# Layer two reordered: expert assignment and latent projections in one block, the expert tiles ahead of the attention units, row fetch and stores inside the attention

## The chip, the core and the metric

The kernel runs on one core of a Trainium2 chip. The metric is the device time of one execution in microseconds (us). The engines are TensorE (PE; PEld is its weight load), VectorE (DVE), ScalarE (ACT), GpSimd (POOL) and SyncE (SP), which here only issues DMAs and waits.

## What is computed

Two layers over eight sequences of 256 tokens with 128 features. Only the second layer is touched:

```python
xn = layernorm(x)
x = x + latent_attention(xn) + top1_experts(xn)
# latent_attention: 16 heads of 8 features, causal, over keys and values read from a
#   64-wide latent c_kv = xn @ W_dkv.T; the weight products are formed first
# top1_experts: aff = xn @ centroids.T; e = argmax(aff); alpha = sigmoid(aff[e])
h = relu(layernorm(xn; ln_g[e], ln_b[e]) @ w1[e].T + b1[e])
out = alpha * (xn + h @ w2[e].T + b2[e]) + (1 - alpha) * xn
```

So the output of the layer is `x + attention + xn + alpha * (h @ w2 + b2)`. The attention and the experts read the same `xn` and are only added up; neither needs the other.

## The kernel before

The first layer is not touched. The second is a row of blocks; each block has one instruction stream for each engine, and a block begins when every engine has left the one before it. `res` (128 partitions x 16 token tiles x 128) gathers the sum, `xnT` is the transposed input.

1. `layer_norm` ("ln1") normalises, transposes through PE and copies `xnT` out with ACT. SP loads the attention's weights meanwhile and waits for them.
2. `latent_attention` ("mla"). SP counts a set of semaphores up by one and then raises `started`, on which PE, ACT and DVE wait. Seven weight steps go back and forth between PE and ACT (L1197, L1328). The projections follow in four column pieces of 512: PE forms `q` and the latent (L1204, L1207), then `k` and `v` (L1214, L1219); ACT copies the high parts, DVE subtracts the low parts (`low`, L1373) and copies `val` (L1384). Then come eight batches of eight units. A unit is a chain over engines: scores on PE, maximum on DVE (L1393, L1394), its two parts written to `mpad` (L1398, L1400), added on PE (L1255), copied by ACT (L1350), transposed scores on PE (L1268), exponential on ACT (L1353). PE's weighted sums of a group (`weigh`, L1281) and the normalising DVE work lag some units behind. POOL copies each batch's values into a padded tile (`place`, L1175): `place(b)` needs `pv_done` of batch b-1, and the first `weigh` of batch b waits for it. While this runs, SP loads the 4.1 MB of packed expert weights (`all_pack`) and writes zeros to the 1.5 MB row buffer `xs`.
3. `dispatch` ("assign"). PE forms the affinities (L1478). DVE runs one long chain: `res += xn`, centring for the expert's own layer norm, the argmax, ranks within each expert, places in the sorted buffer, and rows scaled by their inverse deviation (L1558). It waits for ACT's sigmoid (`alpha`) before `comb` (L1541). POOL then scatters the 16 row tiles to `xs` with one indirect DMA each (L1508). PE transposes `comb` (L1488).
4. `sorted_experts` ("top1"). PE adds `combT @ b2` into `res` (L1630), then 24 sorted tiles of 128 rows run through up- and down-projection with the expert's weights copied by POOL (L1617). Results go to `ys` in groups of four. When all are stored, POOL fetches the rows back with 16 indirect DMAs (L1621, `back`), DVE does `res += alpha * back` (L1721), and SP stores the output in four pieces (L1608). Nothing else is left at that point.

The loop of each engine in a batch is written out by hand; there is no planner.

Of the kernel before, what the change touches and what calls it, by code (L numbers as in the profile page):

```python
# [6 lines left out]
P = 128  # L7
B, T, D = 8, 256, 128
N = B * T
# [82 lines left out]
def layer_norm(nc, stage, x, xn, xnT, ident, first_loads=(), loads_ahead=()):  # L92

    with ExitStack() as ctx:
# [7 lines left out]
        loaded, loaded_ahead = s.sem("loaded"), s.sem("loaded_ahead")  # L103
# [8 lines left out]
        @block.sync  # L112
        def _(sp):
            for dst, src in first_loads:
                sp.dma_start(dst, src).then_inc(loaded, 16)
            for dst, src in loads_ahead:
                sp.dma_start(dst, src).then_inc(loaded_ahead, 16)
            if loads_ahead:
                sp.wait_ge(loaded_ahead, 16 * len(loads_ahead))
# [962 lines left out]
def latent_attention(nc, xnT, res, ident, identb, causal3, causal3T, ones_row, packf, raw, loads_ahead, zeros, zeroed):  # L1082
# [12 lines left out]
    with ExitStack() as ctx:  # L1095
        s = Space(nc, ctx, "mla")
        pack = s.sb("pack", [P, 4, G, P], F32R)
        identr = s.sb("identr", [P, P], F32R)
        uqT, dkvT, oT = s.sb("uqT", [KVL, P]), s.sb("dkvT", [P, KVL]), s.sb("oT", [P, P])
        mq, mqT = s.sb("mq", [P, P]), s.sb("mqT", [P, P])  # L1100
        keffT, veff = s.sb("keffT", [KVL, P]), s.sb("veff", [KVL, P])
        ckvT = s.sb("ckvT", [KVL, N])
        qh, ql, kh, kl = (s.sb(n, [P, N], F32R) for n in ("qh", "ql", "kh", "kl"))
        val = s.sb("val", [P, NT, H, HS + 1])
# [14 lines left out]
        started, chain_sem = s.sem("started"), s.sem("dve_chain")  # L1119
        loaded_ahead, zeros_set = s.sem("loaded_ahead"), s.sem("zeros_set")  # L1120
        pe_step = s.sem("pe_step")
        act_step = s.sem("act_step")
        q_done, lat_done, k_done, v_done = (s.sem(n) for n in ("q_done", "lat_done", "k_done", "v_done"))
        q_hi, k_hi = s.sem("q_hi"), s.sem("k_hi")
        q_split, lat_read, k_split, v_read = (s.sem(n) for n in ("q_split", "lat_read", "k_split", "v_read"))
        names = ("rep_done", "got_k", "s_done", "neg_done", "max_ready", "m_added", "q2_ready", "st_done", "exp_done", "v_placed", "pv_done",
                 "sum_copied", "back_done", "rcp_ready", "normed", "added")
        sems = {n: s.sem(n) for n in names}
        block = ctx.enter_context(nc.Block())
# [24 lines left out]
        @block.sync  # L1154
        def _(sp):
            start_at_one(sp, sems.values())
            sp.sem_inc(started, 1)
            for dst, src in loads_ahead:
                sp.dma_start(dst, src).then_inc(loaded_ahead, 16)
            sp.wait_ge(zeros_set, 1)  # L1160
            for rows in zeroed:
                sp.dma_start(rows, zeros[:]).then_inc(loaded_ahead, 16)
            sp.wait_ge(loaded_ahead, 16 * (len(loads_ahead) + len(zeroed)))

        @block.gpsimd
        def _(pool):
            nc.gpsimd.memset(zeros[:], 0.0).then_inc(zeros_set, 1)
            nc.gpsimd.memset(values[:, :, :, HS + 1:], 0.0)
            pool.wait_ge(started, 1)
            pool.wait_ge(v_read, 4)  # L1170
# [5 lines left out]

            place(0)
            with pool.Fori(1, B) as b:
                place(b)

        def weight_steps():
            tr, mm = "tr", "mm"
            return [(tr, raw["uq"], None, uqT, KVL), (tr, raw["dkv"], None, dkvT, P), (tr, raw["o"], None, oT, P),
                    (mm, raw["dq"], uqT, mq, P), (mm, uqT, raw["dq"], mqT, P),
                    (mm, raw["uk"], mqT, keffT, KVL), (mm, raw["uv"], oT, veff, KVL)]

        @block.tensor
        def _(pe):
            pe.wait_ge(started, 1)
            for n, (kind, a, b, dst, rows) in enumerate(weight_steps()):  # L1190
                if n:
                    pe.wait_ge(act_step, n)
                o = ps_t[0:rows, 0:dst.shape[1]]
                if kind == "tr":
                    nc.tensor.transpose(o, a[:], ident[0:a.shape[0], 0:a.shape[0]]).then_inc(pe_step, 1)
                else:
                    nc.tensor.matmul(o, a[:], b[:], start=True, stop=True).then_inc(pe_step, 1)  # L1197
            pe.wait_ge(act_step, 7)

            for c in range(4):  # L1200
                x = xnT[:, c * CH:(c + 1) * CH]
                if c >= 2:
                    pe.wait_ge(q_split, c - 1)
                nc.tensor.matmul(ps_s[:, c % 2, :], mq[:], x, start=True, stop=True).then_inc(q_done, 1)  # L1204
                if c >= 2:
                    pe.wait_ge(lat_read, c - 1)
                nc.tensor.matmul(ps_st[0:KVL, c % 2, :], dkvT[:], x, start=True, stop=True).then_inc(lat_done, 1)  # L1207
            for c in range(4):
                pe.wait_ge(lat_read, 4)
                if c < 2:  # L1210
                    pe.wait_ge(q_split, 3 + c)
                else:
                    pe.wait_ge(k_split, c - 1)
                nc.tensor.matmul(ps_s[:, c % 2, :], keffT[:], ckvT[:, c * CH:(c + 1) * CH], start=True, stop=True).then_inc(k_done, 1)  # L1214
                if c >= 2:
                    pe.wait_ge(v_read, c - 1)
                for n in range(4):
                    t = c * 4 + n
                    last = nc.tensor.matmul(ps_st[:, c % 2, n * P:(n + 1) * P], ckvT[:, t * P:(t + 1) * P], veff[:], start=True, stop=True)  # L1219
                last.then_inc(v_done, 1)  # L1220
            pe.wait_ge(k_split, 4)
            pe.wait_ge(v_read, 4)

# [100 lines left out]
        def _(act):  # L1324
            act.wait_ge(started, 1)
            for n, (_, _, _, dst, rows) in enumerate(weight_steps()):
                act.wait_ge(pe_step, n + 1)
                nc.scalar.copy(dst[:], ps_t[0:rows, 0:dst.shape[1]]).then_inc(act_step, 1)  # L1328
            for c in range(4):
                act.wait_ge(lat_done, c + 1)  # L1330
                nc.scalar.copy(ckvT[:, c * CH:(c + 1) * CH], ps_st[0:KVL, c % 2, :]).then_inc(lat_read, 1)
                act.wait_ge(q_done, c + 1)
                nc.scalar.copy(qh[:, c * CH:(c + 1) * CH], ps_s[:, c % 2, :]).then_inc(q_hi, 1)
            for c in range(4):
                act.wait_ge(k_done, c + 1)
                nc.scalar.copy(kh[:, c * CH:(c + 1) * CH], ps_s[:, c % 2, :]).then_inc(k_hi, 1)

# [25 lines left out]
        def _(dve):  # L1363
            dve.wait_ge(started, 1)
            link = Chain(dve, chain_sem)
            nc.vector.memset(val[:, :, :, HS:HS + 1], 1.0)
            for k in range(2):
                nc.vector.memset(mpad[k][:].bitcast(F32), 0.0)
            nc.vector.tensor_copy(identr[:], ident[:])
            link(nc.vector.tensor_copy(pack[:], packf[:]))  # L1370

            def low(lo, hi, src):
                return nc.vector.tensor_tensor(lo, src, hi.bitcast(F32), ALU.subtract)  # L1373

            for c in range(4):
                dve.wait_ge(q_hi, c + 1)
                cols = slice(c * CH, (c + 1) * CH)
# [503 lines left out]
```

## Time and profile before

| what | us |
|---|---|
| median of 3 runs | 1062.14 |
| lowest and highest run | 1061.94, 1064.51 |
| the profiled execution's own time | 1060.54 |
| its span, first to last instruction | 1058.7 |
| mean granted TensorE clock (1 is full) | 0.874 |
| second layer, from the start of `layer_norm` at 696.8 | 361.9 |

The profiled execution took 1.84 us more than its span, and the median lies 1.6 us above the profiled execution. Times inside the profile count from the span's start.

### The profile page before, as it was taken

The numbers are of one execution on the slowest core, as the hardware profiler recorded it, in microseconds if no ns is written. First come the engines' busy times: TensorE is split into PE (matmuls) and PEld (weight loads), VectorE is DVE, ScalarE is ACT, GpSimd is POOL, SyncE is SP. The second block draws the span as 40 slices with busy tenths as digits, with TensorE's granted clock in tenths as the row PEclk, the third lists the DMA queues.
The fourth block names the chain that finished last, engine by engine and source line by source line (L and its number), as shares of the span: only waits on it lengthen the run. The fifth ranks groups of instructions, "written<-read, shape, count | busy, mean of one in ns | idle before, by whom it ended". The sixth has DMA issues, their size and how long they took to land. (4 is left out here: it accounts for less than half of the span.)

```text
span 1058.7 us, 20687 instructions
## 1 busy us (share of the span) xinstructions
PE 761.9 (72%) x6848; PEld 577.2 (55%) x6849; DVE 572.9 (54%) x1346; ACT 419.6 (40%) x1162; POOL 289.1 (27%) x303
## 2 busy tenths in 40 slices
PE   1203668956997998996999766618999999834970
PEld 1202434735786776775778655513566665533960
DVE  4596634444554454553557766553567666671431
ACT  1001331344554454553645644413455555420430
POOL 0004607772111011110116777600000000024544
PEclk9999768978999999998999988758699999855995
DMA  1941422775667667467655533116000000001212
GB/s 52 368 177 41 134 67 86 192 218 154 190 185 218 196 206 224 146 194 221 198 138 145 150 99 124 48 49 225 1 1 0 0 0 0 1 13 47 62 44 75
DMA packets 87603, 124.14 MB, mean 117 GB/s; under 512 B 17752, under 2 KB 61408, under 8 KB 85984
## 3 DMA queue, kind: packets, MB, share of 16 engines
q1 hardware_dynamic: 68544, 95.29, 29.6%
q0 software_dynamic: 7168, 14.69, 4.6%
q10 hardware_dynamic: 11808, 13.11, 4.2%
q8 instruction: 45, 0.74, 0.3%
q14 instruction: 38, 0.31, 0.1%
HBM read 72.45 MB, written 50.59 MB: 116 GB/s over the span
## 5 line engine op out<-in xcount | busy, mean ns | idle before, releaser
L964 ACT ACTIVATE attn_sm<-attn_sm,attn_neg 128x128 f32<-128x128 f32 x256 | 99.5, 392 | 49.3 <-DVE attn_neg L1038 45.5
L1007 POOL TENSOR_TENSOR attn_sm<-attn_sm,attn_rc 128x512 f32<-128x512 f32 x34 | 35.3, 1040 | 281.3 <-DVE attn_rc L1042 281.3
L347 POOL DMA_INDIRECT xs<-ln_xn,l_row x96 | 94.2, 981 | 55.2 <-issue 28.8
L995 POOL DMA_INDIRECT ln_xn<-ys,l_row x96 | 93.9, 978 | 29.1 <-issue 23.0
L1353 ACT ACTIVATE mla_prob<-mla_ps_st 128x768 f32<-128x768 f32 x64 | 51.9, 812 | 36.8 <-PE mla_ps_st L1270 36.8
L867 PE MATMUL attn_ps_a<-attn_we,attn_xT 128*128 128x128 f32 x320 | 47.1, 293 | 22.8 <-DMA attn_we<-in_picked 21.6
L1036 DVE TENSOR_TENSOR attn_sm<-attn_ps_s,l_masks 128x512 f32<-128x512 f32 x64 | 43.8, 684 | 36.3 <-PE attn_ps_s L893 36.3
L867 PEld LDWEIGHTS attn_ps_a<-attn_we,attn_xT 128*128 128x128 f32 x320 | 41.6, 201 | 30.6 <-issue 24.6
L1023 DVE SCALAR_TENSOR_TENSOR attn_hid<-attn_th,attn_ps_a 128x256 f32<-128x256 f32 x40 | 16.8, 421 | 75.8 <-ACT attn_th L954 68.6
L1393 DVE TENSOR_REDUCE mla_neg<-mla_ps_s 128x2 f32<-128x256 f32 x64 | 27.2, 424 | 51.5 <-PE mla_ps_s L1249 51.5
L1175 POOL COPY mla_values<-mla_val 128x288 f32 (+1 forms) x8 | 3.6, 452 | 187.2 <-PE mla_ps_o L1283 161.4
L876 PE MATMUL attn_ps_a<-attn_we,attn_hT 64*128 64x128 f32 x320 | 49.9, 301 | 5.1 <-DVE attn_hid L1025 3.2
L838 PE MATMUL attn_ps_a<-l_wv,all_xnT 128*128 128x512 f32 x64 | 37.4, 698 | 16.3 <-ACT attn_vb L674 11.9
L876 PEld LDWEIGHTS attn_ps_a<-attn_we,attn_hT 64*128 64x128 f32 x320 | 36.6, 190 | 22.8 <-DVE attn_hid L1025 10.4
L964 ACT ACTIVATION_READ_ACCUMULATOR attn_sm<-attn_sm,attn_neg 128x1 f32 x256 | 48.4, 189 | 0.0
L1052 DVE SCALAR_TENSOR_TENSOR all_res<-ln_xn,l_weight,all_res 128x128 f32<-128x128 f32 x96 | 27.4, 347 | 32.7 <-DMA ln_xn<-ys,l_row 32.2
L1038 DVE TENSOR_REDUCE attn_neg<-attn_sm 128x4 f32<-128x512 f32 x64 | 43.9, 686 | 2.2
L901 PE MATMUL attn_ps_t<-all_ident,attn_sm 128*128 128x128 f32 x256 | 43.8, 298 | 0.8 <-ACT attn_pt L727 0.8
L924 PE MATMUL attn_ps_w<-l_wo,attn_oT 128*128 128x128 f32 x256 | 37.8, 309 | 8.3 <-ACT attn_oT L972 8.3
L1394 DVE TENSOR_REDUCE mla_neg<-mla_ps_s 128x2 f32<-128x512 f32 x64 | 43.5, 680 | 0.0
L924 PEld LDWEIGHTS attn_ps_w<-l_wo,attn_oT 128*128 128x128 f32 x256 | 35.5, 221 | 11.7 <-ACT attn_oT L972 9.8
L1350 ACT CAST mla_q<-mla_ps_q 128x256 fp32r<-128x256 f32 x64 | 23.8, 373 | 44.7 <-PE mla_ps_q L1255 44.7
(323 smaller groups left out, 1920.4 us busy)
## 6 DMA issues: line engine op xcount, KB each, us to landing
attn_we<-in_picked SPq DMA_DIRECT2D x160, 128.0 KB, 2.7
vrows<-attn_vb SPq DMA_DIRECT2D x64, 192.0 KB, 4.3
attn_v2s<-vrows SPq DMA_DIRECT2D x16, 768.0 KB
xs<-route_zeros SPq DMA_DIRECT2D x10, 1024.0 KB, 15.8
ys<-attn_yg SPq DMA_DIRECT2D x40, 256.0 KB, 3.2
attn_xg<-xs ACTq DMA_DIRECT2D x38, 256.0 KB, 3.3
all_pack<-in_pack SPq DMA_DIRECT2D x1, 4120.0 KB
attn_v2l<-vloc SPq DMA_DIRECT2D x32, 128.0 KB
```

The source lines that it names most:

```text
L347: pool.indirect_dma_start(out=xs, out_offset=bass.IndirectOffsetOnAxis(ap=row[:, q:q + 1], axis=0), in_=xn[:, q // PICKS, :], in_offset=No ...
L838: last = nc.tensor.matmul(flat, x.rearrange("d (m t) -> d t m", t=W)[:, j, :], wv[:, what[3] * CH:(what[3] + 1) * CH], start=True, stop=True)
L867: last = nc.tensor.matmul(bank[:, t, :], xT[bp % 2][:, t, :], we[bp % 3][:, t, 0:2 * FF], start=True, stop=True)
L876: last = nc.tensor.matmul(bank[:, q, :], hT[bp % 2][rows, q, :], we[bp % 3][rows, 2 * q + j, 2 * FF:], start=True, stop=True)
L901: last = nc.tensor.transpose(ps_t[:, j, :], sm[n % 4][:, j, :], ident[:])
L924: last = nc.tensor.matmul(ps_w[:, p % 4, :], oT[:, h, :], wo[:, h, :], start=(h == 0), stop=(h == HP - 1))
L964: last = nc.scalar.activation(sm[n % 4][:, j, :], sm[n % 4][:, j, :], ACT.Exp, bias=neg[n % 4][:, j:j + 1], accum_out=tot[n % 4][:, j:j + 1])
L995: pool.indirect_dma_start(out=back[:, q % NT, :], out_offset=None, in_=ys, in_offset=bass.IndirectOffsetOnAxis(ap=row[:, n * K + k:n * K + ...
L1036: nc.vector.tensor_tensor(sm[n % 4][:], ps_s[n % 2][:], masks[:, kind], ALU.add).then_inc(masked, 1)
L1038: nc.vector.tensor_reduce(neg[n % 4][:], sm[n % 4][:], AX_X, ALU.max, negate=True).then_inc(max_ready, 1)
L1353: done(nc.scalar.activation(prob[u % 4][:], ps_st[:, :, 0:3 * P], ACT.Exp, scale=SC), "exp_done")
L1394: done(nc.vector.tensor_reduce(neg[u % 2][:, 1, :], ps_s[:, :, P:3 * P], AX_X, ALU.max, negate=True), "neg_done")
```

## The change

It does four things in the second layer.

- `layer_norm` also loads what the assignment needs and zeroes `xs`, from a piece of `back` that POOL clears.
- `dispatch_and_project` is one block of the old `dispatch` and the weight steps and projections of the attention. On ACT the weight steps stand between the square and the sigmoid; on PE they and the affinities come first, then the ranks, the projections, and last the transposes of `comb`. On DVE the whole assignment comes first, then the casts of `ident` and `pack` and the low parts. Projection results live in tiles of the outer scope (`m`). SP loads the expert weights in four pieces.
- `sorted_experts` follows, without the fetch, the last addition and the stores; SP waits for the last stores to `ys`.
- `latent_attention` comes last, with only the units. POOL, after `place(0)`, issues the 16 row fetches, multiplies `back` by `alpha` in two instructions of 128x1024, and then for each batch runs `place(b)` and `finish(b-1)`: one addition of `res` into `back`, on which SP stores the batch.

```diff
-def layer_norm(nc, stage, x, xn, xnT, ident, first_loads=(), loads_ahead=()):
+def layer_norm(nc, stage, x, xn, xnT, ident, first_loads=(), loads_ahead=(), zeros=None, zeroed=()):
...
+            for rows in zeroed:
+                sp.dma_start(rows, zeros[:].rearrange("p n d -> p (n d)")[:, 0:CH]).then_inc(loaded_ahead, 16)
             if loads_ahead:
-                sp.wait_ge(loaded_ahead, 16 * len(loads_ahead))
+                sp.wait_ge(loaded_ahead, 16 * (len(loads_ahead) + len(zeroed)))
...
+def dispatch_and_project(nc, xn, xnT, res, ident, identb, consts, cT, comb, alpha, slot, eid, combT, xs, packf, raw, m, loads_ahead):
...
         @block.tensor
         def _(pe):
-            pe.wait_ge(started, 1)
+            for n in range(NT):
+                last = nc.tensor.matmul(ps_aff[:, n, :], xnT[:, n * P:(n + 1) * P], cT[:], start=True, stop=True)
+            last.then_inc(aff_ready, 1)
             for n, (kind, a, b, dst, rows) in enumerate(weight_steps()):
...
             pe.wait_ge(act_step, 7)
+            pe.wait_ge(hot_ready, 1)
...
+            nc.tensor.matmul(ps_count, consts["onesb"][:], aheadb[:, :, NT - 1], start=False, stop=True).then_inc(counted, 1)
             for c in range(4):
                 x = xnT[:, c * CH:(c + 1) * CH]
...
+            pe.wait_ge(comb_ready, 1)
+            for c in range(4):
+                if c >= 2:
+                    pe.wait_ge(combT_ready, c - 1)
+                for n in range(4):
+                    last = nc.tensor.transpose(ps_T[:, c % 2, n * P:(n + 1) * P], comb[:, 4 * c + n, :], ident[:])
+                last.then_inc(T_ready, 1)
 
         @block.scalar
         def _(act):
-            act.wait_ge(started, 1)
+            act.wait_ge(centred, 1)
+            nc.scalar.square(sq[:], xn[:]).then_inc(summed, 1)
             for n, (_, _, _, dst, rows) in enumerate(weight_steps()):
...
+            act.wait_ge(best_ready, 1)
+            nc.scalar.activation(alpha[:], best[:], ACT.Sigmoid).then_inc(alpha_ready, 1)
...
             link(nc.vector.tensor_copy(eid[:], owner[:]))
+            nc.vector.memset(val[:, :, :, HS:HS + 1], 1.0)
+            nc.vector.tensor_copy(identr[:], ident[:])
+            nc.vector.tensor_copy(pack[:], packf[:])
...
-def sorted_experts(nc, res, ident, pack, b2, combT, alpha, slot, eid, xs, ys, out_v):
+def sorted_experts(nc, res, ident, pack, b2, combT, eid, xs, ys):
...
-            for n in range(NT):
-                pool.indirect_dma_start(out=back[:, n, :], out_offset=None, in_=ys,
...
+def latent_attention(nc, res, ident, identb, causal3, causal3T, ones_row, m, back, alpha, slot, ys, out_v):
...
+            with sp.Fori(0, B) as b:
+                after(sp, summed, b + 1)
+                sp.dma_start(out_v[:, bass.ds(b * 2, 2), :], back[:, bass.ds(b * 2, 2), :]).then_inc(stored, 16)
...
+            def finish(b):
+                need("added", (b + 1) * G)
+                tiles = back[:, bass.ds(b * 2, 2), :]
+                done(nc.gpsimd.tensor_tensor(tiles, tiles, res[:, bass.ds(b * 2, 2), :], ALU.add), "summed")
+
+            place(0)
+            for k in range(2):
+                for n in range(k * NT // 2, (k + 1) * NT // 2):
+                    pool.indirect_dma_start(out=back[:, n, :], out_offset=None, in_=ys,
+                                            in_offset=bass.IndirectOffsetOnAxis(ap=slot[:, n:n + 1], axis=0)).then_inc(fetched[k], 16)
+            for k in range(2):
+                pool.wait_ge(fetched[k], 16 * NT // 2)
+                tiles = slice(k * NT // 2, (k + 1) * NT // 2)
+                nc.gpsimd.tensor_tensor(back[:, tiles], back[:, tiles], spread(alpha[:, tiles], D), ALU.mult).then_inc(scaled, 1)
+            pool.wait_ge(scaled, 2)
+            with pool.Fori(1, B) as b:
+                place(b)
+                finish(b - 1)
+            finish(B - 1)
...
-            dispatch(nc, xn, xnT, res, ident, sorts, cT, comb, alpha, slot, eid, combT, xs)
-            sorted_experts(nc, res, ident, pack, b2, combT, alpha, slot, eid, xs, ys, out_v)
+            dispatch_and_project(nc, xn, xnT, res, ident, identb, sorts, cT, comb, alpha, slot, eid, combT, xs, packf, raw, m, [(pack[:, 2 * k:2 * k + 2], d["pack1"][:, 2 * k:2 * k + 2]) for k in range(4)])
+            sorted_experts(nc, res, ident, pack, b2, combT, eid, xs, ys)
+            latent_attention(nc, res, ident, identb, consts["causal3"], consts["causal3T"], consts["ones_row"], m, back, alpha, slot, ys, out_v)
```

## Rows read from the trace of the kernel before

**Rows 1.** Windows: stretch, its length, busy time (instructions) of each engine, clock.

```profile
925.30:968.30 43.00, 10.97 (x52) 9.13 (x52) 20.39 (x43) 6.76 (x6) 15.84 (x16) 0.50 0.07 25
1025.40:1058.70 33.30, 0.00 (x0) 0.00 (x0) 4.55 (x16) 0.00 (x0) 15.19 (x16) 0.54 0.26 71
```

**Rows 2.** Timeline of `layer_norm` and the attention's opening: start, duration, engine, line.

```profile
700.15 0.43 SPq L117 DMA_DIRECT2D all_packf<-in_packs  x1
...
711.56 0.59 ACT L144 COPY all_xnT<-ln_ps_tr 128x512 f32<-128x512 f32 x1 [0.27 <-PE ln_ps_tr L153]
...
713.40 0.42 PE L1195 MATMUL mla_ps_t<-all_ident,all_W_uq 128*64 128x128 f32 x1 [1.88 <-SPq L1157]
...
714.46 1.21 DVE L1370 CAST mla_pack<-all_packf 128x2048 fp32r<-128x2048 f32 x1
...
719.80 0.26 ACT L1328 COPY mla_veff<-mla_ps_t 64x128 f32<-64x128 f32 x1 [0.78 <-PE mla_ps_t L1197]
...
725.29 0.69 DVE L1373 TENSOR_TENSOR mla_ql<-mla_ps_s,mla_qh 128x512 fp32r<-128x512 f32 x1 [9.62 <-ACT mla_qh L1333]
...
738.60 0.68 DVE L1384 COPY mla_val<-mla_ps_st 128x512 f32<-128x512 f32 x1
...
739.42 0.35 PE L1231 MATMUL mla_ps_q<-mla_kh,mla_pack 128*128 128x256 f32 x1 [1.20 <-DVE mla_val L1384]
```

**Rows 3.** Timeline from the attention's last addition through the assignment to the experts.

```profile
925.03 0.22 DVE L1418 TENSOR_TENSOR all_res<-all_res,mla_y 128x64 f32<-128x64 f32 x1
...
925.58 4.62 PE L1478 MATMUL assign_ps_aff<-all_cT,all_xnT 128*128 128x8 f32 x21 [1.09 <-PEq L1095]
...
932.76 1.91 ACT L1494 ACTIVATE assign_sq<-all_xn 128x2048 f32<-128x2048 f32 x1 [12.76 <-DVE all_xn L1518]
...
935.98 0.22 ACT L1496 ACTIVATE all_alpha<-assign_best 128x16 f32<-128x16 f32 x1
...
940.38 0.36 DVE L1541 TENSOR_TENSOR all_comb<-assign_own,all_alpha 128x128 f32<-128x128 f32 x1
...
940.79 3.57 PE L1488 MATMUL assign_ps_combT<-all_ident,all_comb 128*8 128x128 f32 x16 [2.23 <-DVE all_comb L1541]
...
944.82 1.30 POOL L1508 DMA_INDIRECT xs<-all_xn,all_slot  x1 [40.41 <-DVE all_xn L1558]
...
946.72 0.18 DVE L1563 CAST all_eid<-assign_owner 128x24 int32<-128x24 f32 x1
...
964.27 0.97 POOL L1508 DMA_INDIRECT xs<-all_xn,all_slot  x1 [0.31 <-issue]
...
968.35 7.16 PE L1630 MATMUL top_ps_h<-all_b,all_combT 8*128 8x128 f32 x32 [23.98 <-PEq L1450]
```

**Rows 4.** Windows of the projections (4 us) and of two attention stretches.

```profile
720.00:724.00 4.00, 3.89 (x4) 0.79 (x4) 0.00 (x0) 0.06 (x1) 0.00 (x0) 0.50 0.93 404
724.00:728.00 4.00, 4.00 (x9) 1.01 (x8) 1.38 (x2) 2.12 (x4) 0.00 (x0) 0.99 1.19 396
...
739.40:773.60 34.20, 30.34 (x241) 19.40 (x242) 17.75 (x55) 17.22 (x33) 0.45 (x1) 0.75 0.01 1
...
795.30:817.00 21.70, 20.32 (x201) 13.07 (x202) 14.94 (x49) 12.07 (x24) 0.45 (x1) 1.00 0.00 0
```

**Rows 5.** Timeline of POOL and DVE inside one attention unit.

```profile
903.96 0.45 POOL L1175 COPY mla_values<-mla_val 128x288 f32 x1 [21.27 <-PE mla_ps_o L1283]
904.03 0.39 DVE L1400 TENSOR_TENSOR mla_mpad<-mla_neg,mla_mpad 128x4 fp32r<-128x4 f32 x1
```

**Rows 6.** Groups of POOL over the span: busy us and mean ns of one.

```profile
L1007 POOL TENSOR_TENSOR attn_sm<-attn_sm,attn_rc 128x512 f32<-128x512 f32 x34 | 35.3, 1040 | 281.3 <-DVE attn_rc L1042 281.3
```

**Rows 7.** The chain that ended last, from the experts' last store.

```profile
1025.36 2.29 DMA ys<-top_yg
...
1028.43 1.00 POOL top_back L1621
...
1050.35 0.53 DVE all_res L1721 x2
```

More of the change, by code:

```diff
@@ L1096, in latent_attention @@
         s = Space(nc, ctx, "mla")
[L1097 to L1104, printed above, removed]
+        pack, identr, qh, ql, kh, kl, val = (m[n] for n in ("pack", "identr", "qh", "ql", "kh", "kl", "val"))
         values = s.sb("values", [P, 2, H, ROW])
@@ L1118, in latent_attention @@
         ps_o = s.psum("o", [P, CH])
[L1119 to L1125, printed above, removed]
+        started = s.sem("started")
+        fetched = [s.sem(f"fetched{k}") for k in range(2)]
+        scaled, summed, stored = s.sem("scaled"), s.sem("summed"), s.sem("stored")
         names = ("rep_done", "got_k", "s_done", "neg_done", "max_ready", "m_added", "q2_ready", "st_done", "exp_done", "v_placed", "pv_done",
@@ L1157, in _ @@
             sp.sem_inc(started, 1)
[L1158 to L1163, printed above, removed]
+            with sp.Fori(0, B) as b:
+                after(sp, summed, b + 1)
+                sp.dma_start(out_v[:, bass.ds(b * 2, 2), :], back[:, bass.ds(b * 2, 2), :]).then_inc(stored, 16)
+            sp.wait_ge(stored, 16 * B)
         @block.gpsimd
         def _(pool):
[L1167 removed]
             nc.gpsimd.memset(values[:, :, :, HS + 1:], 0.0)
             pool.wait_ge(started, 1)
[L1170 removed]
             need, done = tools(pool)
@@ L1189, in _ @@
             pe.wait_ge(started, 1)
[L1190 to L1222, printed above, removed]
             need, done = tools(pe)
@@ L1364, in _ @@
             dve.wait_ge(started, 1)
-            link = Chain(dve, chain_sem)
-            nc.vector.memset(val[:, :, :, HS:HS + 1], 1.0)
             for k in range(2):
                 nc.vector.memset(mpad[k][:].bitcast(F32), 0.0)
[L1369 to L1377, printed above, removed]
-                low(ql[:, cols], qh[:, cols], ps_s[:, c % 2, :]).then_inc(q_split, 1)
-            for c in range(4):
-                dve.wait_ge(k_hi, c + 1)
-                cols = slice(c * CH, (c + 1) * CH)
-                low(kl[:, cols], kh[:, cols], ps_s[:, c % 2, :]).then_inc(k_split, 1)
-                dve.wait_ge(v_done, c + 1)
-                nc.vector.tensor_copy(val[:, c * 4:(c + 1) * 4, :, 0:HS],
-                                      ps_st[:, c % 2, :].rearrange("p (n h d) -> p n h d", n=4, h=H)).then_inc(v_read, 1)
             need, done = tools(dve)
@@ L1833, in program @@
             packf = s.sb("packf", list(d["packs"].shape))
-            layer_norm(nc, "ln1", res, xn, xnT, ident, (), [(raw[n[2:]][:], w[n]) for n in names] + [(packf[:], d["packs"])])
             sort_names = ("steps", "numbers", "goes_on", "below", "onesb")
```

601 lines of the change are left out of this document (323 added, 278 removed).

## The prediction, made before the changed kernel ran

> **What bounds the kernel now.** I read the windows by stage first. In the assignment's 43.0 us PE is busy for 10.97 us, ACT for 6.76 and DVE for 20.39, and in the last 33.3 us PE and ACT do nothing at all [rows 1]. Those two stretches are where an order can gain; the attention's steady batches have PE busy for 20.32 of 21.70 us at the full clock [rows 4], so nothing hides there on PE, while POOL is free (0.45 us). The timeline then says what ends each stretch. The assignment is first a DVE chain up to 944.82, then sixteen scatters on POOL until 965.24, and the experts begin at 968.35 [rows 3]. The chain that ended last closes with the experts' last store at 1027.65, sixteen row fetches from 1028.43 on, and the last addition at 1050.88 [rows 7]; 7.82 us of store and program end follow to 1058.7.
>
> **The merged block.** I count from the first affinity matmul (925.58 before, [rows 3]).
> - The weight steps now stand on ACT between square and sigmoid. The square ends at 934.67, that is 9.1 us in [rows 3]. The first step's matmul is done by then; from its end (713.82) to the last copy (720.06) the steps took 6.2 us [rows 2], so ACT is through at 15.3. The sigmoid ended 1.53 us after the square, its table load included [rows 3]: `alpha` comes at 16.9. DVE took it at 940.38, or 14.8. So DVE's chain stalls for 2.0 us, and everything behind it on DVE (places, scaled rows, `eid`) and on POOL (scatters) moves by that. The ranks on PE, now behind the weight steps, come at about 16 and are not last.
> - Scatters: first at 19.2 before, 21.3 now; the last ends 39.7 + 2.0 = 41.7; the next block began 3.1 us after that end [rows 3]. Length by this path: 42.8 + 2.0 = 44.8.
> - Projections: DVE is through with `eid` at 21.3 + 2.0 = 23.4 [rows 3]; memset and the casts (`pack` 1.21, [rows 2]) take it to about 25. From the first low part to the last copy of `val` took 14.0 us (725.29 to 739.28, [rows 2]). That gives 39; against it PE restarts after some idle time, and the granted clock was 0.50, the 1.2 of its two levels 1.2 and 2.4 GHz, for 720 to 724 and rose only after these dense 4 us [rows 4], so I add 2: 41. The transposes of `comb` follow, 3.6 us at the low level [rows 3], less at the full one, and a copy: 43 to 45. The two paths are nearly equal; I take the scatters as last.
> - Scatters beside DVE: the first one, beside DVE's scaling, took 1.30 instead of 0.97 us [rows 3]. Lower bound 0, upper bound the 1.21 us cast wholly on the path. I take 0.5: length 45.3.
>
> A rule speaks against the new order here. The Trainium skill, "SBUF — State Buffer", section "SBUF: two separate sides", says that a DVE copy from SBUF to SBUF in fp32 keeps GpSimd from writing the descriptors of its indirect DMAs until it ends; the casts of `ident` and `pack` now run just when POOL scatters. By that rule the scatter path grows by at most about 1.4 us instead of my 0.5. No row here has such a cast beside an indirect DMA.
>
> Loads cost nothing: after `packf` (700.15) follow seven small loads and six zeroing ones. At 0.47 us an issue the last goes out near 707; 1.57 MB at the 404 GB/s that [rows 4] show takes 3.9 us, so 711 at the latest, before ACT's end at 712.15 [rows 2]. If that cover is short it costs what lies beyond, 0 to 2 us. The 4.1 MB of weights take some 10 us at that rate, in a block of 45.
>
> Before, weight steps, projections, assignment and the block openings took 968.35 - 712.15 - 185.83 = 70.4 us (the attention's units: 739.42 to 925.25, [rows 2, 3]). Now: opening 0.3 (925.25 to 925.58) + 45.3 + the attention's opening with its `started` semaphore, 1.25 (712.15 to 713.40, [rows 2]) = 46.9. Gain 23.5.
>
> **The experts** keep their work: 968.35 to 1027.65, 59.3 us, now with the wait for the last store at the block's end instead of on POOL.
>
> **The attention.** Units: 185.8 as before. They began at the low clock before, too (0.75 in the first 34.2 us, [rows 4]). At the steady pace the ten units up to there would take 27.1, so the low start cost at most 7; without it, or twice over, the bounds are -7 and +7, and I take 0. POOL's new queue: `place(0)`, sixteen fetches at the scatters' pace (20.4 us, [rows 3]), a landing (some 2.3 as the last store's, [rows 7]), two multiplications of 1024 columns, 2.1 us each by the 1.04 of 512 [rows 6]. With `place(0)`'s 0.45 it is free some 27 us after the units start; behind it waits `place(1)`, and behind that the first `weigh` of batch 1 on PE. `place(1)` could run at 34.2 [rows 4]: some 7 us of slack, cost 0; beyond the slack it costs one for one. `finish` waits for `added`, and the next `place` is over a dozen us away.
>
> **The end.** Before: 1027.65 to 1058.7, 31.05 us. Now: POOL's last addition, 0.65 with its semaphore (half of 1.04, [rows 6]), and the same 7.82 from the last compute instruction to the end. Gain 22.6. What covers the fetches and multiplications is the first ten units (34.2 us, [rows 4]); without any cover they would cost their 27 us again.
>
> **Sum.** 23.5 + 22.6 - 1.4 = 44.7 us. Span 1058.7 - 44.7 = 1014.0; the profiled execution's own time 1060.54 - 44.7 = 1015.8; the median of runs lies 1.6 above that: 1017.5.
>
> **The rivals.**
> - *Projections last in the merged block.* If PE stays at the low level from 25 us on, the 14.0 us double: 25 + 28 + transposes 3.6 = 57 at worst, half of that effect is likelier, 51; 6 to 11 us more, 1023.5 to 1029. For it: PE waits on ACT and DVE there, and the whole assignment ran at 0.50 [rows 1]. Against: before, the same chain of work ran at full clock once its first 4 us had been dense [rows 4].
> - *The attention disturbed.* POOL's multiplications hit the chain fully (+2.8), the fetches slow it as well, or the low start lasts longer (+7): 1021 to 1027. This holds also the case that the fetches are not hidden, `place(1)` being late.
> - *A better start.* The units reach the full clock sooner (-7) and nothing stalls (-1.9): 1009 to 1012.
> - *Slower.* The attention now follows the experts directly and its units stay at the low clock. A batch has 20.32 us of PE work in 21.70 [rows 4]; at half the clock about 40, 19 more. The 44.7 us are gone when 2.4 of the eight batches run so; all eight would give 1170. For it: the first 34 us had 0.75. Against: the batches after it ran at 1.00 with the same matmuls and the same waits [rows 4].
>
> **How the numbers follow.** My case 62 in 100, with its own range 1013 to 1022. Projections last 15, disturbed attention 13, better start 7, slower 3. The range 1010 to 1029 reaches into the two dearer rivals and the better one and leaves out their far ends and the slow case, together less than 2 in 10. About 0.3%, 3.2 us, is what a measurement tells from no change. All cases but the slow one are far below that: faster 0.96, within 0.01, slower 0.03.
>
> **What would show it.** Right: the merged block some 45 us long with PE, ACT and DVE ended before POOL's scatters, DVE idle about 2 us ahead of `comb` for ACT's sigmoid; the 24 tiles in 57 us; the units in 186 us, `place(1)` released by PE and not by POOL's own queue; between the last DVE addition and the span's end some 8.5 us. Wrong: a merged block that ends on `val` or on ACT's copy of `combT`, at clock 0.5; L1400 or L1418 stretched to 2 us beside POOL's multiplications; batches longer than 21.7 us after the first; `layer_norm` ending on SP's wait for the zeros.

## The result, and the profile after

The changed kernel took 1020.35 us (median of 4 runs, 1019.90 to 1021.13) against 1062.04 (4 runs, 1061.04 to 1064.51) of the kernel before, measured beside it: ratio 0.9605, 95% interval 0.9587 to 0.9622. Predicted were 1017.5 us, with a range of 1010 to 1029. Its profiled execution has a span of 1019.3 us and an own time of 1021.13; the sum was made for the span, 1014.0, so the sum was 5.3 us short.

Windows of the changed kernel, one for the merged block, one for the experts' tiles, then the first batch of units (from `place(0)` to `place(1)`), a later batch, and the end. Columns: stretch, length, busy time (instructions) of PE, PEld, DVE, ACT, POOL, clock, DMA share, GB/s.

```profile
712.50:757.80 45.30, 34.46 (x119) 18.41 (x119) 29.67 (x58) 15.28 (x28) 16.50 (x16) 0.69 0.31 117
757.80:815.30 57.50, 56.77 (x440) 55.52 (x440) 24.38 (x76) 23.54 (x72) 24.97 (x24) 0.88 0.18 52
819.10:859.07 39.97, 34.01 (x241) 21.85 (x242) 20.73 (x57) 17.33 (x33) 19.41 (x19) 0.62 0.11 28
880.82:902.57 21.75, 20.37 (x201) 13.12 (x201) 15.00 (x49) 12.07 (x24) 1.19 (x3) 1.00 0.02 6
1011.10:1019.30 8.20, 0.00 (x0) 0.00 (x0) 0.00 (x0) 0.00 (x0) 0.72 (x1) 0.50 0.05 17
```

The last line answers to the 33.3 us without PE and ACT in [rows 1]: 8.2 are left. The fourth answers to the steady batch of [rows 4], 21.70: POOL's addition and its store cost a batch 0.05 us at most. The third is the one that went wrong: 39.97 us at a clock of 0.62 where [rows 4] have 34.20 at 0.75.

The timeline of the changed kernel around the merged block's two disputed places, and its end (start, duration, engine, line):

```profile
712.58 1.20 PE L1154 MATMUL assign_ps_few<-all_cT,all_xnT 128*128 128x8 f32 x5 [0.93 <-PEq L95]
...
729.00 0.22 ACT L1209 ACTIVATE all_alpha<-assign_best 128x16 f32<-128x16 f32 x1
...
729.25 0.37 DVE L1263 TENSOR_TENSOR all_comb<-assign_own,all_alpha 128x128 f32<-128x128 f32 x1 [1.77 <-ACT all_alpha L1209]
...
733.69 1.28 POOL L1230 DMA_INDIRECT xs<-all_xn,all_slot  x1 [36.23 <-DVE all_xn L1280]
...
735.28 0.98 POOL L1230 DMA_INDIRECT xs<-all_xn,all_slot  x1 [0.30 <-issue]
...
736.32 1.20 DVE L1288 CAST all_m_pack<-all_packf 128x2048 fp32r<-128x2048 f32 x1
736.56 1.79 POOL L1230 DMA_INDIRECT xs<-all_xn,all_slot  x1 [0.30 <-issue]
...
738.66 0.96 POOL L1230 DMA_INDIRECT xs<-all_xn,all_slot  x1 [0.30 <-issue]
...
753.44 0.68 DVE L1302 COPY all_m_val<-assign_ps_st 128x512 f32<-128x512 f32 x1
...
753.81 0.96 POOL L1230 DMA_INDIRECT xs<-all_xn,all_slot  x1 [0.30 <-issue]
...
757.88 7.17 PE L1360 MATMUL top_ps_h<-all_b,all_combT 8*128 8x128 f32 x32 [2.54 <-PEq L1101]
```

`comb` waited 1.77 us for ACT's sigmoid, the first scatter came 21.1 us after the first affinity matmul, and the third scatter, beside the cast of `pack`, took 1.79 us where the ones behind it take 0.96. POOL's last scatter ended at 754.77, DVE's last copy at 754.12, ACT's last copy of `combT` at 755.95, and the experts began 3.11 us after POOL. That the scatters, with their landing, were last and not ACT is seen across the profiles below: in the kernels where ACT ended 0.7 or 1.6 us before POOL's last scatter (casts_first, sigmoid_first) the experts began the same 3.11 us after it.

The timeline of the changed kernel where the first batch of units lost its time, POOL's two multiplications (one row, x2) and the instructions of the unit beside them:

```profile
837.31 0.95 POOL L1539 DMA_INDIRECT all_back<-ys,all_slot  x1 [0.30 <-issue]
837.48 0.17 DVE L1696 CAST mla_mpad<-mla_neg 128x4 fp32r<-128x4 f32 x1
...
839.52 3.75 POOL L1544 TENSOR_TENSOR all_back<-all_back,all_alpha 128x1024 f32<-128x1024 f32 x2
...
840.20 0.68 DVE L1692 TENSOR_REDUCE mla_neg<-mla_ps_s 128x2 f32<-128x512 f32 x1
...
840.91 2.41 DVE L1696 CAST mla_mpad<-mla_neg 128x4 fp32r<-128x4 f32 x1
843.35 0.17 DVE L1698 TENSOR_TENSOR mla_mpad<-mla_neg,mla_mpad 128x4 fp32r<-128x4 f32 x1
...
843.57 0.69 PE L1585 MATMUL mla_ps_q<-all_m_identr,mla_mpad 128*128 128x128 f32 x2 [2.41 <-DVE mla_mpad L1698]
```

Windows of the changed kernel, four microseconds each, over the same place and behind it:

```profile
839.00:843.00 4.00, 2.03 (x17) 1.44 (x16) 3.11 (x3) 1.53 (x4) 3.98 (x3) 0.93 0.11 28
843.00:847.00 4.00, 3.43 (x30) 1.97 (x31) 2.47 (x10) 1.18 (x2) 0.28 (x1) 0.50 0.00 0
847.00:851.00 4.00, 4.00 (x24) 3.32 (x22) 2.16 (x7) 1.93 (x4) 0.00 (x0) 0.50 0.00 0
851.00:855.00 4.00, 3.97 (x40) 2.27 (x41) 2.01 (x6) 1.56 (x3) 0.00 (x0) 0.73 0.01 4
```

The cast of 128x4, which took 0.17 us beside a fetch, took 2.41 from 840.91 and ended when both multiplications had ended (843.27). PE stood dry for 2.41 us. The clock, 0.93 over the first of these four windows, was 0.50, its lower level, over the next two and 0.73 over the fourth.

The chain ended as foreseen:

```profile
1010.86 0.22 DVE L1716 TENSOR_TENSOR all_res<-all_res,mla_y 128x64 f32<-128x64 f32 x1
1011.16 0.72 POOL L1534 TENSOR_TENSOR all_back<-all_back,all_res 128x256 f32<-128x256 f32 x1 [16.86 <-DVE all_res L1716]
1012.09 0.38 SPq L1518 DMA_DIRECT2D out<-all_back  x1
```

### The profile page after: what moved, and what is told of

The parts are those of the page before. It is cut to its first block and busy times, and to the rows that moved or that the text cites. A ratio compares the mean times of both kernels' runs of the same rounds, so it can differ in the third digit from the quotient of the medians.

```text
span 1019.3 us, 20739 instructions
## 1 busy us (share of the span) xinstructions
PE 768.5 (75%) x6848; PEld 580.8 (57%) x6849; DVE 571.2 (56%) x1330; ACT 419.5 (41%) x1165; POOL 298.5 (29%) x313
## 5 line engine op out<-in xcount | busy, mean ns | idle before, releaser
L885 PEld LDWEIGHTS attn_ps_a<-attn_we,attn_hT 64*128 64x128 f32 x320 | 36.6, 190 | 22.8 <-DVE attn_hid L1034 10.4
L1692 DVE TENSOR_REDUCE mla_neg<-mla_ps_s 128x2 f32<-128x512 f32 x64 | 43.6, 681 | 0.0
L845 PE MATMUL attn_ps_a<-all_xnT,l_wq 128*128 128x128 f32 x256 | 38.2, 297 | 1.0 <-DVE attn_kk L693 1.0
```

Source lines behind the costliest of these rows:

```text
L885: last = nc.tensor.matmul(bank[:, q, :], hT[bp % 2][rows, q, :], we[bp % 3][rows, 2 * q + j, 2 * FF:], start=True, stop=True)
L1692: done(nc.vector.tensor_reduce(neg[u % 2][:, 1, :], ps_s[:, :, P:3 * P], AX_X, ALU.max, negate=True), "neg_done")
```

## The experiments

My theory after the result: POOL's multiplications hold DVE's cast, PE runs dry, and the clock falls; the fetches and the colder start cost next to nothing. The rival: the fetches beside the units, or the start right behind the experts, cost the 5 us.

One kernel's runs spread by up to 9.5 us (the kernel before by up to 10.4), and the profiles differ in the untouched first layer: in the eleven from the changed kernel on, the square of `layer_norm` began anywhere from 701.62 to 706.44. So beside the medians I compare lengths of stages inside each profile. "Block" goes from the end of `layer_norm`'s last copy to the experts' first matmul, "experts" from there to `place(0)`, "units" to the end of DVE's last addition, "end" to the end of the span; "layer" is the span's end, read to 0.1 us, less the start of the square. `layer_norm` itself, from that square to its last copy, took 10.43 or 10.44 us in all of them but fetch_before (10.23).

| kernel | block | experts | `place(0)` to `place(1)` | units | end | layer | median |
|---|---|---|---|---|---|---|---|
| changed | 45.61 | 61.25 | 39.94 | 191.95 | 8.22 | 317.47 | 1020.35 |
| no_multiply | 45.60 | 61.11 | 35.24 | 186.79 | 8.26 | 312.20 | 1016.10 |
| late_multiply | 45.60 | 61.11 | 35.12 | 188.20 | 8.22 | 313.56 | 1018.50 |
| gap_multiply | 45.61 | 60.85 | 35.11 | 186.59 | 8.20 | 311.68 | 1014.63 |
| fetch_before | 45.58 | 85.52 | 36.22 | 187.35 | 8.26 | 336.95 | 1043.64 |
| sigmoid_first | 45.81 | 61.37 | 39.94 | 191.72 | 8.24 | 317.57 | 1019.70 |
| casts_first | 44.77 | 60.38 | 39.34 | 190.89 | 8.28 | 314.76 | 1019.89 |
| weights_first | 42.89 | 60.53 | 38.74 | 190.06 | 8.44 | 312.36 | 1020.16 |
| combined | 42.91 | 60.61 | 35.11 | 186.24 | 8.47 | 308.66 | 1015.69 |
| changed_again | 45.61 | 61.16 | 39.92 | 191.98 | 8.27 | 317.45 | 1019.60 |
| combined_again | 42.87 | 60.94 | 35.24 | 186.30 | 8.51 | 309.06 | 1016.53 |

The first four experiments were measured together, beside the kernel before at 1061.84 us (7 runs), then the next four (1063.18, 11 runs), and then the last two (1063.49, 11 runs).

**No multiplication.** The two instructions are left out.

```diff
             for k in range(2):
                 pool.wait_ge(fetched[k], 16 * NT // 2)
-                tiles = slice(k * NT // 2, (k + 1) * NT // 2)
-                nc.gpsimd.tensor_tensor(back[:, tiles], back[:, tiles], spread(alpha[:, tiles], D), ALU.mult).then_inc(scaled, 1)
-            pool.wait_ge(scaled, 2)
```

> The changed kernel without POOL's two multiplications of the fetched rows by alpha (the output then lacks that weighting); fetches, place and additions stay. Theory lock: the multiplications hold back DVE's cast into mpad by 2.2 us (2.41 instead of 0.17), PE runs dry, its clock falls, and that is about 5.0 of the 6.1 us by which the units are longer than before. Then place(1) is released some 35 us after the first unit matmul (40.0 now), the units take 187 us and a run 1015.3 us. Rival fetches: the sixteen row fetches beside the units, or the start at the low clock, make the difference: 39 to 40 us to place(1), 191 to 192 us of units, 1020 us.

Measured: 1016.10 us (4 runs, 1012.96 to 1018.87), ratio 0.9560 (0.9510 to 0.9609). The units took 186.79 us, 5.2 less, with all sixteen fetches still beside them. That is more than the 4.7 us by which the units had missed the sum's 187.2.

**The multiplications later.** They run behind `place(1)`, when the clock has long risen.

```diff
+            place(1)
             for k in range(2):
                 pool.wait_ge(fetched[k], 16 * NT // 2)
...
             pool.wait_ge(scaled, 2)
-            with pool.Fori(1, B) as b:
+            finish(0)
+            with pool.Fori(2, B) as b:
```

> The two multiplications moved behind place(1), where the units have the full clock; nothing else changed. Theory lock: DVE's cast is held back for 2 us or more again. If only the lock costs, that is 2 to 2.5 us and the run takes 1017.5; if a dry PE of 2 us also brings the clock down there, it costs the same 5 us and the run takes 1020. In both place(1) comes at 35 us. Rival fetches: place(1) still at 39 to 40 us, and the run at 1020 or, with a lock of its own, 1022.

Measured: 1018.50 us (4 runs, 1017.66 to 1020.10), ratio 0.9592 (0.9546 to 0.9639). The first batch is back at 35.12 us, the second takes 23.92 instead of 21.74. Its windows of four microseconds from `place(1)` on:

```profile
856.00:860.00 4.00, 3.02 (x22) 1.94 (x22) 3.07 (x6) 1.82 (x4) 4.00 (x3) 1.00 0.00 0
860.00:864.00 4.00, 3.56 (x33) 2.32 (x34) 2.70 (x10) 1.18 (x2) 0.88 (x2) 0.70 0.11 33
864.00:868.00 4.00, 3.69 (x31) 2.47 (x30) 1.94 (x8) 2.20 (x5) 0.00 (x0) 0.88 0.00 0
868.00:872.00 4.00, 3.79 (x42) 2.40 (x40) 3.09 (x10) 2.25 (x5) 0.00 (x0) 1.00 0.00 0
```

And its timeline: POOL's pair and DVE's two writes of `mpad` in the two units that meet it.

```profile
856.17 0.29 DVE L1700 TENSOR_TENSOR mla_mpad<-mla_neg,mla_mpad 128x4 fp32r<-128x4 f32 x1
...
856.41 3.74 POOL L1545 TENSOR_TENSOR all_back<-all_back,all_alpha 128x1024 f32<-128x1024 f32 x2
...
858.70 1.48 DVE L1698 CAST mla_mpad<-mla_neg 128x4 fp32r<-128x4 f32 x1
```

Here the cast took 1.31 us longer than its usual 0.17 (the 0.29 of L1700 before it is beside `place(1)`, as in [rows 5]), and `place(2)` came 2.2 us late, with the clock at 0.70 and 0.88 behind the stall. What the wait cost and what the clock cost can be told apart by the ends of DVE's casts into `mpad`, one for each of the 64 units, counted in us from `place(0)`. The sixth is the one held in the changed kernel, the twelfth the one held here.

| kernel | 5th | 6th | 11th | 12th | 14th | 64th | last addition |
|---|---|---|---|---|---|---|---|
| no_multiply | 18.52 | 21.85 | 35.24 | 38.11 | 43.59 | 179.08 | 186.79 |
| changed | 18.52 | 24.18 | 39.94 | 42.81 | 48.31 | 183.85 | 191.95 |
| late_multiply | 18.52 | 21.87 | 35.25 | 39.30 | 45.71 | 181.15 | 188.20 |
| fetch_before (below) | 18.50 | 21.98 | 36.21 | 39.10 | 44.57 | 180.01 | 187.35 |

Against no_multiply the changed kernel is 2.3 us late at the held cast, 4.7 five casts on, and 4.8 at the last: 2.3 for the wait and 2.4 for the slow clock behind it. The late version is 1.2 late at its held cast and 2.1 two casts on, and stays there: 1.2 for the wait and 0.9 for the clock. So the stall was paid twice in both places, and it cost less in the second, where the wait was shorter and the clock low for less of the time behind it. That whole units differ by 5.2 and 1.4 instead of 4.8 and 2.1 comes from the stretch behind the last cast. It took 8.10 us in the changed kernel, 7.71 without multiplications and 7.05 here, at a mean clock of 0.52, 0.60 and 0.71.

**The multiplications in gaps.** One of 256 columns for each batch, each started when DVE has just written `mpad` and turns to PSUM.

```diff
+            def weight(b):
+                tiles = back[:, bass.ds(b * 2, 2), :]
+                nc.gpsimd.tensor_tensor(tiles, tiles, spread(alpha[:, bass.ds(b * 2, 2)], D), ALU.mult).then_inc(scaled, 1)
+                pool.wait_ge(scaled, b + 1)
+
+            need("max_ready", 7)
+            weight(0)
             with pool.Fori(1, B) as b:
                 place(b)
+                need("max_ready", b * U + 3)
+                weight(b)
                 finish(b - 1)
```

> The multiplication cut into one of 128x256 for each batch, each waiting until DVE has written mpad in the batch's third unit, so that it runs while DVE reads PSUM. Theory lock: no DVE cast meets a POOL instruction, the units take 187 to 188 us, a run 1015.5 to 1016.5. Rival fetches: 191 us of units, 1020.

Measured: 1014.63 us (4 runs, 1012.82 to 1019.97), ratio 0.9565 (0.9510 to 0.9620). The work is done in full and the units take 186.59 us, as without it. Its timeline at the first of them:

```profile
842.68 0.17 DVE L1703 CAST mla_mpad<-mla_neg 128x4 fp32r<-128x4 f32 x1
842.88 0.17 DVE L1705 TENSOR_TENSOR mla_mpad<-mla_neg,mla_mpad 128x4 fp32r<-128x4 f32 x1
843.05 0.42 DVE L1710 COPY mla_sumT<-mla_ps_o 128x256 f32<-128x256 f32 x1
...
843.24 0.61 POOL L1546 TENSOR_TENSOR all_back<-all_back,all_alpha 128x256 f32<-128x256 f32 x1 [4.37 <-DVE mla_mpad L1705]
844.25 0.42 DVE L1698 TENSOR_REDUCE mla_neg<-mla_ps_s 128x2 f32<-128x256 f32 x1 [0.78 <-PE mla_ps_s L1586]
...
845.31 0.17 DVE L1703 CAST mla_mpad<-mla_neg 128x4 fp32r<-128x4 f32 x1
```

The 0.61 us lie between two casts that keep their 0.17, beside a copy out of PSUM that keeps its 0.42. And its windows over the place where the changed kernel fell to 0.50:

```profile
818.50:853.62 35.12, 31.04 (x241) 19.72 (x242) 18.44 (x57) 17.20 (x33) 16.26 (x19) 0.72 0.12 32
838.00:842.00 4.00, 3.74 (x35) 2.44 (x37) 2.31 (x9) 2.32 (x6) 0.87 (x1) 0.94 0.12 33
842.00:846.00 4.00, 3.78 (x40) 2.45 (x32) 3.05 (x11) 2.48 (x5) 0.61 (x1) 1.00 0.00 0
846.00:850.00 4.00, 3.76 (x44) 2.35 (x44) 2.35 (x8) 1.70 (x5) 0.00 (x0) 1.00 0.01 4
```

**The fetches ahead of the units.** Fetches and multiplications move to the end of the experts' block.

```diff
+def sorted_experts(nc, res, ident, pack, b2, combT, eid, xs, ys, back, alpha, slot):
...
+            for k in range(2):
+                pool.wait_ge(y_stored[k], GROUPS // 2 * 16)
+            for k in range(2):
+                for n in range(k * NT // 2, (k + 1) * NT // 2):
+                    pool.indirect_dma_start(out=back[:, n, :], out_offset=None, in_=ys,
+                                            in_offset=bass.IndirectOffsetOnAxis(ap=slot[:, n:n + 1], axis=0)).then_inc(fetched[k], 16)
+            for k in range(2):
+                pool.wait_ge(fetched[k], 16 * NT // 2)
...
```

> The row fetches and the multiplications undone as to place: they run at the end of the experts' block as before the change, and only place, additions and stores stay beside the units. The cover theory: sixteen fetches (20.0), a landing (2.5) and one multiplication (1.9) come on the path, 24.4 us, and the units are rid of the lock, 5 us: 1039.5 to 1040 us. Rival: the fetches were mostly not hidden beside the units either, then the run is 1025 to 1030.

Measured: 1043.64 us (4 runs, 1042.81 to 1044.97), ratio 0.9826 (0.9779 to 0.9873). The experts' stage is 24.3 us longer (85.52 against 61.25), the units, now undisturbed, 4.6 shorter: 19.5 us more in the layer. The two spans differ by 23.9 us, and the other 4.4 lie in the first layer (the square began at 706.25 against 701.83). With neither fetch nor multiplication beside them the units take 187.35 us, with the fetches alone 186.79. This kernel's units ran at the low clock for longer (0.50 from 20.5 to 24.5 us after `place(0)`, against 1.00 in no_multiply), so the cleaner comparison is the five units ahead of that, all at 0.50: the fifth cast ends at 18.50 us without fetches and at 18.52 beside them. The fetches were hidden whole, and the rival falls.

**The sigmoid ahead of the weight steps.**

```diff
+            act.wait_ge(best_ready, 1)
+            nc.scalar.activation(alpha[:], best[:], ACT.Sigmoid).then_inc(alpha_ready, 1)
             for n, (_, _, _, dst, rows) in enumerate(weight_steps()):
...
-            act.wait_ge(best_ready, 1)
-            nc.scalar.activation(alpha[:], best[:], ACT.Sigmoid).then_inc(alpha_ready, 1)
```

> Only ACT's order changes: the sigmoid stands ahead of the seven weight copies, so alpha is there about 1.5 us after the square, some 5.8 us sooner than in the changed kernel. Theory (the stall of 1.8 us ahead of comb is what the weight steps cost, but PE's ranks stand behind the same weight steps): comb no longer waits, yet the counting matmuls come only when the last weight copy is done, about 17 us into the block, and DVE waits there instead; the block stays 45.3 us within 0.5, the time within 1 us of the changed kernel's 1020.35. Rival (the sigmoid alone is late): the block is 43.5 us and the time about 1018.5.

Measured: 1019.70 us (5 runs, 1018.84 to 1025.75), ratio 0.9594 (0.9562 to 0.9626). The block is 45.81 us. Its timeline shows the stall two lines on:

```profile
731.88 0.36 DVE L1263 TENSOR_TENSOR all_comb<-assign_own,all_alpha 128x128 f32<-128x128 f32 x1
...
734.21 0.29 DVE L1265 TENSOR_TENSOR assign_over<-assign_ps_few,all_steps 128x128 f32<-128x128 f32 x1 [1.97 <-PE assign_ps_few L1171]
```

`comb` no longer waits; the counts from PE, queued behind the same weight steps, come 1.97 us late instead. What delays the block is the weight steps, not ACT's order.

**The casts in `layer_norm`.** The memset of `val` and the casts of `ident` and `pack` run on DVE while ACT copies `xnT`.

```diff
+def layer_norm(nc, stage, x, xn, xnT, ident, first_loads=(), loads_ahead=(), zeros=None, zeroed=(), prep=None):
...
+            if prep:
+                packf, m = prep
+                nc.vector.memset(m["val"][:, :, :, 8:9], 1.0)
+                nc.vector.tensor_copy(m["identr"][:], ident[:])
+                dve.wait_ge(packed, 16)
+                nc.vector.tensor_copy(m["pack"][:], packf[:])
...
-            nc.vector.memset(val[:, :, :, HS:HS + 1], 1.0)
-            nc.vector.tensor_copy(identr[:], ident[:])
-            nc.vector.tensor_copy(pack[:], packf[:])
```

> The memset of val and the casts of ident and pack run on DVE at the end of layer_norm, while ACT still copies, so that no cast stands beside POOL's scatters and DVE begins the low parts some 1.4 us sooner. Theory (a cast holds the scatter beside it, 1.79 instead of 0.96 us): all scatters after the first take 0.96 to 0.99, the block is 44.5 us (0.8 less), the time about 1019.5. Rival (the long third scatter has another cause, such as a full queue): the third stays at 1.8 and the block at 45.3, or layer_norm gets longer by what the block saves.

Measured: 1019.89 us (5 runs, 1019.38 to 1022.00), ratio 0.9595 (0.9564 to 0.9627). The block is 44.77 us, 0.84 less, with `layer_norm` as long as before. Its timeline: the second and third scatter.

```profile
736.79 0.97 POOL L1236 DMA_INDIRECT xs<-all_xn,all_slot  x1 [0.30 <-issue]
738.07 0.96 POOL L1236 DMA_INDIRECT xs<-all_xn,all_slot  x1 [0.30 <-issue]
```

The third takes 0.96 us without a cast beside it: the cast had held it for 0.83.

**Five weight steps in `layer_norm` as well.** They run between PE's start and its transposes; two remain in the block, behind the sigmoid.

```diff
+            if prep:
+                nc.scalar.activation(std[:], ident[:, 0:NT], ACT.Sqrt)
+                for n in range(4):
+                    take_weight(act, n)
...
+            if prep:
+                pe.wait_ge(raw_loaded, 16 * 6)
+                for n in range(5):
+                    if n:
+                        pe.wait_ge(act_step, n)
+                    turn_weight(n)
...
-            return [(tr, raw["uq"], None, uqT, KVL), (tr, raw["dkv"], None, dkvT, P), (tr, raw["o"], None, oT, P),
-                    (mm, raw["dq"], uqT, mq, P), (mm, uqT, raw["dq"], mqT, P),
-                    (mm, raw["uk"], mqT, keffT, KVL), (mm, raw["uv"], oT, veff, KVL)]
+            return [(mm, raw["uk"], mqT, keffT, KVL), (mm, raw["uv"], oT, veff, KVL)]
```

> As the run before, and besides five of the seven weight steps in layer_norm, between PE's transposes and ACT's copies of its start, the other two behind the sigmoid. Theory (the block's length is DVE's chain plus scatters plus the stall and the held scatter): comb starts 14.8 us after the block's first matmul instead of 16.7, the last scatter ends about 39.5 and the experts begin 42.5 us after it (2.8 less than 45.3), layer_norm ends at 712.3 as before; time about 1017.5. Rival (PE and ACT of the projections are the real limit, which ended only 1 us before the scatters): the block stays above 44 us and ends on ACT's copy of combT. Second rival: the five steps make layer_norm longer by as much.

Measured: 1020.16 us (6 runs, 1016.15 to 1021.13), ratio 0.9589 (0.9559 to 0.9619). The block is 42.89 us, 2.72 less, and `layer_norm` no longer, so the mechanism holds; the median does not show it. Of the layer's 5.1 us the units give 1.9 (190.06). The held cast ends 24.18 us after `place(0)`, as in the changed kernel, so it is not the wait that got shorter. Windows from the end of that cast (the sixth) to `place(1)`, in no_multiply, weights_first, casts_first and changed:

```profile
843.91:857.30 13.39, 12.52 (x131) 8.07 (x130) 9.40 (x31) 7.51 (x15) 0.01 (x1) 1.00 0.01 2
842.68:857.24 14.56, 13.45 (x129) 8.75 (x130) 9.36 (x31) 7.22 (x14) 0.00 (x0) 0.88 0.01 2
843.11:858.27 15.16, 13.99 (x129) 8.94 (x130) 9.36 (x31) 7.24 (x14) 0.00 (x1) 0.82 0.01 2
843.32:859.07 15.75, 15.22 (x129) 10.04 (x130) 9.51 (x31) 7.35 (x14) 0.00 (x0) 0.69 0.01 2
```

The same work took 13.39 us at a clock of 1.00 and 14.56, 15.16 and 15.75 at 0.88, 0.82 and 0.69. So the 2.4 us that the changed kernel lost behind the held cast go with the clock. Weights_first gained 1.2 here and another 1.2 behind the last cast (6.91 us against 8.10), and lost 0.5 in the batches between. Why the clock stayed low for less of the time in it is not shown.

**Both together.** The edits of the last experiment and of the gaps.

> The run before together with the weighting batch by batch (256 columns each, put where DVE's chain has a gap). Theory: both gains add, block 42.5 and units 186.6 instead of 45.3 and 192.0: 1020.35 - 2.8 - 5.4, about 1012.2 us, faster than both kernels. Rival (they meet on the low clock at the units' start, which costs more if the block before is shorter): 1014 to 1016.

Measured: 1015.69 us (5 runs, 1014.52 to 1017.38), ratio 0.9556 (0.9525 to 0.9587). Block 42.91, units 186.24: both gains add, 8.8 us in the layer. The median is only 4.7 us under the changed kernel's, where the theory had 8. It lies in the rival's range, but the rival's reason is ruled out: the units are as short as with the gaps alone.

**The changed and the combined kernel side by side.** Both unchanged, measured together.

> The changed kernel itself, beside the combined one. Theory: from layer_norm's square to the end of the span 317.5 us, within 0.5, as in its first profile; the first layer before it varies by some us from run to run whatever the kernel; time 1020.4 within 2.

Measured: 1019.60 us (6 runs, 1014.64 to 1024.12), ratio 0.9583 (0.9552 to 0.9614); layer 317.45, as expected.

> The combined kernel, beside the changed one on the same chip. Its second layer was 8.8 us shorter in the profile (308.7 against 317.5 from layer_norm's square to the end), its median only 4.7 us. Theory (the first layer's length is chance and hid the rest): the second layer is again 308.7 within 0.5, and the median lies 7 to 10 us under that of the changed kernel of this call. Rival (the first layer is lengthened by these edits, though none of its lines change): its square starts 2 to 3 us later than the changed kernel's again, and the medians differ by 4 to 6 us.

Measured: 1016.53 us (5 runs, 1014.64 to 1018.84), ratio 0.9559 (0.9535 to 0.9583); layer 309.06. The stages repeat within 0.4 us. The medians differ by 3.1 us, which neither theory gave. Both times the combined kernel's first layer ended later (704.04 and 706.44 against 701.83 and 703.55). Without an edit to `layer_norm` the seven profiles of the changed kernel and its variants lie between 701.62 and 706.33, so I can't tell chance from an effect. That the combined kernel's second layer is 8.4 to 8.8 us shorter is shown; how much of it the whole kernel keeps stays open, and against the gap version, whose median was 1014.63 beside another set of runs, no difference can be told. Both are some 4.4% faster than the kernel before.

## Why the prediction was right or wrong

By its own steps, from the profile (1014.0 predicted, 1019.3 measured):

- **`layer_norm`**: 712.15 predicted, 712.27 measured. The zeroing DMAs ended their issue at 707.3 and were covered, as argued.
- **The merged block**: 45.3 predicted, 45.30 measured, from 712.58 to 757.88, and for the reason given, scatters last. That it agrees to the hundredth is luck, as small misses cancel: inside it the stall for the sigmoid was 1.77 instead of 2.0, the first scatter came 21.1 after the start (21.3 predicted), and the cast beside the scatters cost 0.83 instead of 0.5 (from the first scatter to the end of the last it took 21.1, where 20.4 + 0.5 were predicted). The Trainium skill's rule ("SBUF — State Buffer", section "SBUF: two separate sides") gave at most 1.4 for it; the third scatter's 1.79 us beside the cast, and 0.96 in the run without one, agree with the rule, at a smaller price. One detail missed: ACT's copy of `combT` ended 1.2 us after POOL's last scatter was issued, not before it, and DVE only 0.65 us before, so the rival that has the projections last was near. The sigmoid experiment refines the cause: ACT's order alone would not have spared the stall.
- **The experts**: 60.55 predicted with their opening, 61.24 measured. The ten profiles without the fetches in this stage have 60.4 to 61.4, so the 0.7 is within their spread.
- **The attention's units**: this step failed. "POOL beside DVE: ... I take 1.4" is the mis-sized term. The units were 187.2 predicted and 191.95 measured, 4.7 more; against the run without multiplications they cost 5.2. The victim was a short DVE instruction of the chain, as the prediction said, but the cast one line earlier (L1696, L1398 before), and it waited for both multiplications, 2.24 us more than usual. The upper bound of 4.2 counted only the lock. By the ends of the casts the wait cost the chain 2.3 us, and the clock, down to 0.50 behind it, another 2.4. In the later place these were 1.2 and 0.9. So the wait was sized about right, 1.4 lying between 1.2 and 2.3, and what was missing is the clock's answer to a stall. The prediction had the clock only as part of a rival, as a longer low start, and not as the consequence of a stall. The low start itself cost 0.9 (35.1 against the 34.2 of [rows 4]) where I took 0; the first four microseconds of the units ran at 0.50, before the change at 0.72. By mechanism this is the rival "the attention disturbed", POOL's multiplications hitting the chain fully, and not my case, though the time lies in my case's own range.
- **The fetches**: hidden as predicted. POOL was free 24.1 us after `place(0)` (27 predicted), `place(1)` was released by PE, and on the path they and the multiplications cost 24.3.
- **The end**: 8.47 predicted, 8.22 measured.

The misses add up: 0.1 of `layer_norm`, 0.0 of the block, 0.7 of the experts, 4.7 of the units, less 0.25 at the end, 5.3 us. That the median came only 2.9 us above the forecast is chance: the prediction put the median some 1.6 us over the profiled execution, and it lay 0.8 us below it.

The Trainium skill's rule in "SBUF — State Buffer", section "Who interferes with whom", says that copies and casts of DVE in their two-port modes contend with GpSimd and that the lock lasts for the whole instruction, while a reduction does not contend. The trace agrees: the cast ended 0.05 us after the second multiplication, and the reduction L1692 (out of PSUM), beside the same multiplications, kept its 0.68 us. The cast was not let in between the two. In all five profiles with both multiplications in this place it began during the first and ended with the second, after 2.37 to 3.01 us.

## What to carry to other kernels

A piece of work moved to an idle engine is hidden only if it shares nothing with the chain: cost POOL's elementwise work beside a DVE chain by up to its whole uninterrupted run, and if it must be there, cut it into pieces that fit between two of DVE's short SBUF instructions and start it from the one before. Price a stall of PE twice, once for the wait and once for the slow microseconds behind it: here 2.3 and 2.4 us, and in the later place 1.2 and 0.9. And where a first layer's length is uncertain by more than the effect, compare stages inside the profiles and say what the whole then does.

## What the runs showed of the hardware that was not expected

- A cast of 128x4 waited through two POOL instructions issued one behind the other, 2.41 us instead of 0.17, and was not let in between them, in five profiles of five.
- After 2.41 us without a matmul, the clock having read 0.93, it was 0.50 for the eight microseconds from 843 on, with PE busy again, and the five units behind the stall took 2.4 us longer than at full clock. After the shorter wait in the later place (PE idle for 1.21 us) it read 0.70, 0.88 and then 1.00, and 0.9 us were lost behind the wait.
- POOL's row fetches and DVE's small casts did not hold each other up: a cast kept its 0.17 us inside a fetch of 0.95, and the first five units ended within 0.02 us of each other with the fetches beside them and without.
